# Routing of a batch placed inside the next batch's causal attention, with the masking, the return of the experts' rows and a projection rearranged

### What is the reference?

```python
probs = jax.nn.softmax(jnp.where(causal, scores, -1e9), axis=-1)        # 4 batches, 16 heads of 16, 512 x 512
x = x + jnp.einsum('bhqk,bkhd->bqhd', probs, v).reshape(B, T, 256) @ Wproj
flat = layernorm(x, ln2_g, ln2_b).reshape(-1, 256)                       # N = 2048 tokens
gates = softmax(flat @ Wgate)                                            # 8 experts
_, top_inds = top_k(gates, 2)
pos = cumsum(mask, axis=0) * mask - 1        # the token's seat in each queue; mask: the two chosen
exp_in = zeros((8, 512, 256)).at[e_flat, p_eff].set(flat[t_flat], mode='drop')
hmid = gelu(einsum('ecd,edf->ecf', exp_in, W1) + b1, approximate=False)  # 256 -> 1024
exp_out = einsum('ecf,efd->ecd', hmid, W2) + b2
moe = zeros((N, 256)).at[t_flat].add(exp_out[e_flat, p_g] * gate[:, None])
return x + moe
```

### What was edited?

- Causal attention and routing are one stage, `attend_and_route`. Projection, norm, gates, choice, seats and scatters of a batch are laid between the key tiles of the next batch's four groups (`routing_of`); those of the last batch follow behind its attention. Seats are counted on from batch to batch (`taken_before`).
- The diagonal blocks of the scores get no triangle by matmul; GpSimd sets the entries above the diagonal to zero after the exponentials (`select`), and the products with the values wait for that.
- The residual stream is stored to the output before the experts, and the experts' rows are added to it in DRAM by the indirect DMA itself (`compute_op=ALU.add`); `returned`, its zero fill, its reading back and the additions are gone. An expert's DMAs wait for those of the expert before.
- The weights of the first two experts are loaded within the attention stage, into the space of the stacked queries and keys of even batches.
- In the cross attention, turning and projection of the last batch's queries move from ahead of the attention into its first groups, and `wq` has a tile of its own.

The helpers for logits, choice, labels and addresses do what `experts` did, for one batch (128x32 instead of 128x128) in place of four.

```diff
-        returned = nc.dram_tensor("returned", (TOPK * N, D), F32).ap()
...
     def q_of(b):
-        return 3 + 2 * b
+        return 3 + 2 * b if b < B - 1 else turn_of(b)
...
+        def queries(b):
+            pe.wait_ge(*xt_ready(0, b + 1))
+            project(pe, ps, bank_pair(q_of(b)), wq, xnt[b % 2]).then_inc(*q_ps.up())
+        for b in range(B - 1):
+            turn_x(b)
             if b == 0:
...
+            if group == 1:
+                queries(B - 1)
             scores(group, 1)
             for b, half in outs(group):
...
-            sp.dma_start(returned.rearrange("(p a) n -> p a n", p=P), spread(zeros[:, 0:D], TOPK * N // P)).then_inc(zeroed.sem, 16)
...
+def routing_of(group, n):
+    b, phase = group // NG - 1, group % NG
+    return (b, phase, n) if b >= 0 else (-1, 0, 0)
...
+            b, phase, _ = routing_of(group, n)
+            if b >= 0:
+                if phase == 0 and n >= 6:
+                    take("out", b, n - 6)
...
+            sp.wait_ge(*score_ps(0, 2 * TT * NG * (B - 1)))
+            for a in range(2):
+                first.weights(sp, i, a, a)
...
+            def select(u):
+                lo = u % TT * P
+                for pair in range(2):
+                    seen = probs[:, u % 2, 2 * pair:2 * pair + 2, lo:lo + P]
+                    pool.wait_ge(*probs_ready(0, 2 * u + pair + 1))
+                    pool.affine_select(seen, seen, [[0, 2], [1, P]], ALU.is_ge, 0.0, base=0, channel_multiplier=-1).then_inc(*cut_off.up())
+            def keep(b):
+                pool.wait_ge(*added(0, 2 * (b + 1)))
+                pool.tensor_tensor(here(xs, b), here(xs, b), here(x1, b), ALU.add).then_inc(*kept.up())
+            def gain(b):
+                pool.wait_ge(*const_in(0, 1))
+                pool.wait_ge(*norm.done(b, TT))
+                pool.tensor_tensor(xn[:], xn[:], spread(ln2[:, 0, :], TT), ALU.mult).then_inc(*gained.up())
+            def offset(b):
+                pool.wait_ge(*gained(b, 1))
+                pool.wait_ge(*kept(0, b + 1))
+                pool.tensor_tensor(here(x1, b), xn[:], spread(ln2[:, 1, :], TT), ALU.add).then_inc(*h2_ready.up())
+            def scatter(b, n):
+                if b == 0 and n == 0:
+                    pool.wait_ge(*zeroed(0, 1))
+                pool.wait_ge(*rows_ready(b, 1))
+                pool.wait_ge(*labelled(b, 1))
+                for k in range(TOPK):
+                    pool.indirect_dma_start(queues, bass.IndirectOffsetOnAxis(to_row[:, b, k, n:n + 1], 0), rows[:, b * TT + n, :], None,
+                                            bounds_check=E * CAP - 1, oob_is_err=False).then_inc(first.scattered.sem, 16)
+            pool.memset(onesr[:], 1.0).then_inc(*ones_set.up())
+            pool.memset(taken_before[:], 0.0).then_inc(*ones_set.up())
             for a in range(2):
                 pool.memset(v1[a][:], 1.0).then_inc(*v_ones.up())
-            for n in range(2 * B):
-                b, half = divmod(n, 2)
-                here = slice(b * TT + 2 * half, b * TT + 2 * half + 2)
-                pool.wait_ge(*added(0, n + 1))
-                pool.tensor_tensor(xs[:, here, :], xs[:, here, :], x1[:, here, :], ALU.add).then_inc(*kept.up())
+            for u in range(tiles_all):
+                group, n = divmod(u, TT)
+                select(u)
+                b, phase, _ = routing_of(group, 2 * n)
+                if b >= 0:
+                    if phase == 1 and n == 0:
+                        keep(b)
+                    if phase == 1 and n == 1:
+                        norm.root(pool, b, neghalf)
+                    if phase == 2 and n == 0:
+                        gain(b)
+                    if phase == 2 and n == 1:
+                        offset(b)
+                    if phase == 0 and b:
+                        scatter(b - 1, n)
+            for n in range(2):
+                scatter(B - 2, n)
+            norm.root(pool, B - 1, neghalf)
+            for n in range(2, TT):
+                scatter(B - 2, n)
+            for n in range(TT):
+                scatter(B - 1, n)
...
-                    pe.matmul(ps[:, bank, lo:T], k6[b % 2][0:STACK + 2, h, lo:lo + P], q6[b % 2][0:STACK + 2, h, lo:T],
-                              start=True, stop=False, skip_group_check=True)
-                    m = pe.matmul(ps[:, bank, lo:lo + P], identb[:], first.trib[:, 1, :], start=False, stop=True, skip_group_check=True)
+                    m = pe.matmul(ps[:, bank, lo:T], k6[b % 2][0:STACK + 2, h, lo:lo + P], q6[b % 2][0:STACK + 2, h, lo:T],
+                                  start=True, stop=True, skip_group_check=True)
...
                 b, g, lo = group // NG, group % NG, kt * P
-                pe.wait_ge(*probs_ready(0, 2 * (u + 1)))
+                pe.wait_ge(*cut_off(0, 2 * (u + 1)))
...
+            def residual(b, half):
+                entry = at["out", b, half]
+                dve.wait_ge(*max_ps(0, entry + 1))
+                at_x = x1[:, b * TT + 2 * half:b * TT + 2 * half + 2, :]
+                dve.tensor_tensor(at_x, at_x, ps[:, 4 + entry % 2, :].rearrange("p (t d) -> p t d", t=2), ALU.add).then_inc(*max_done.up())
+                dve.wait_ge(*done(entry))
+                dve.sem_inc(*added.up())
...
+                    if b >= 0:
+                        if phase == 0 and n >= 6:
+                            residual(b, n - 6)
+                        if phase == 1 and n == 0:
+                            dve.wait_ge(*added(0, 2 * (b + 1)))
+                            norm.moments(dve, b)
+                        if phase == 3:
+                            if n == 1:
+                                dve.wait_ge(*const_in(0, 1))
+                                logits_less_peak(b)
+                            elif n == 3:
+                                softmax(b)
+                            elif n in (4, 5):
+                                candidates(n - 4)
+                                lowest(b, n - 4)
+                            elif n == 6:
+                                labels(b)
+                                places(b)
+                            elif n == 7:
+                                addresses(b)
+            b = B - 1
...
             finish(GROUPS - 1)
             for half in range(2):
-                residual(B - 1, half, half)
+                residual(b, half)
             dve.wait_ge(*added(0, 2 * B))
-
-
-def route_inputs(nc, sb, ps, ident, neghalf, h2, ln2, wgate, logits):
...
+            norm.moments(dve, b)
+            dve.tensor_tensor(here(xs, b), here(xs, b), here(x1, b), ALU.add).then_inc(*kept.up())
+            dve.wait_ge(*norm.done(b, TT))
+            dve.tensor_tensor(xn[:], xn[:], spread(ln2[:, 0, :], TT), ALU.mult).then_inc(*gained.up())
+            dve.wait_ge(*gained(b, 1))
+            dve.wait_ge(*kept(0, b + 1))
+            dve.tensor_tensor(here(x1, b), xn[:], spread(ln2[:, 1, :], TT), ALU.add).then_inc(*h2_ready.up())
+            logits_less_peak(b)
+            softmax(b)
+            for k in range(TOPK):
+                candidates(k)
+                lowest(b, k)
+            labels(b)
+            places(b)
+            addresses(b)
+            queue_lengths()
+def experts(nc, i, sb, ps, ident, first, y, queues, out):
...
             sp.wait_ge(*few_ready(0, 1))
             sp.wait_ge(*scattered(0, 1))
             for a in range(2):
                 inputs(a, a)
+            for b in range(B):
+                sp.dma_start(out[b].rearrange("(t p) d -> p t d", p=P), y[:, b * TT:(b + 1) * TT, :]).then_inc(stored.sem, 16)
             with sp.Fori(0, E // 2 - 1) as turn:
                 for a in range(2):
                     sp.wait_ge(*yo_ready[a](turn, 1))
-                    weights(2 * turn + 2 + a, a)
+                    first.weights(sp, i, 2 * turn + 2 + a, a)
                     inputs(2 * turn + 2 + a, a)
             for a in range(2):
                 sp.wait_ge(*yo_out[a](E // 2 - 1, 1))
-            for b in range(B):
-                for k in range(TOPK):
-                    sp.dma_start(back[k][:, b * TT:(b + 1) * TT, :],
-                                 returned[k * N + b * T:k * N + (b + 1) * T, :].rearrange("(t p) d -> p t d", p=P)).then_inc(back_in[b].sem, 16)
-            for b in range(B):
-                sp.wait_ge(*mixed(0, TOPK * (b + 1)))
-                sp.dma_start(out[b].rearrange("(t p) d -> p t d", p=P), y[:, b * TT:(b + 1) * TT, :]).then_inc(stored.sem, 16)
             sp.wait_ge(*stored(0, 1))
         @block.gpsimd
         def _(pool):
-            pool.wait_ge(*zeroed(0, 1))
-            pool.wait_ge(*rows_ready(0, 1))
-            pool.wait_ge(*labelled(0, 2))
-            for n in range(NT):
-                for k in range(TOPK):
-                    pool.indirect_dma_start(queues, bass.IndirectOffsetOnAxis(to_row[:, k, n:n + 1], 0), rows[:, n, :], None,
```

(70 more changed lines are left out.)

444 lines of the change are left out of this document (212 added, 232 removed).

### Where does the old version spend its time?

One profiled execution on the slowest core, in us unless ns is written; L12 is line 12 of the kernel. 1 busy time (PEld: TensorE's weight loads), 2 busy tenths in 40 slices (PEclk: granted clock), 3 DMA queues, 4 the chain that ended last, 5 costly groups with the idle time before them and its releaser, 6 DMA issues. The chain is left out here.

```text
span 947.0 us, 10940 instructions
## 1 busy us (share of the span) xinstructions
PE 688.2 (73%) x3982; PEld 440.7 (47%) x3983; DVE 483.5 (51%) x963; ACT 272.2 (29%) x376; POOL 156.9 (17%) x139
## 2 busy tenths in 40 slices
PE   6558999389999986488888888644304969788760
PEld 3325665256747663144444444344304656657450
DVE  5437887385699887567777676363200111101014
ACT  2214333163514334234444443311001212122100
POOL 1000000130142423100000101131372111111110
PEclk9669999799999999579999999955555988889895
DMA  7942000477001043232222100001511343341208
GB/s 207 251 113 68 3 3 3 186 238 260 1 1 67 11 151 113 95 93 68 69 68 69 35 2 1 1 1 58 173 56 52 123 141 120 112 146 58 85 11 277
DMA packets 61783, 85.01 MB, mean 90 GB/s; under 512 B 9587, under 2 KB 47347, under 8 KB 59934
## 3 DMA queue, kind: packets, MB, share of 16 engines
q1 hardware_dynamic: 55278, 75.61, 26.2%
q10 hardware_dynamic: 3376, 4.00, 1.4%
q0 software_dynamic: 3072, 4.67, 1.4%
HBM read 54.19 MB, written 25.74 MB: 84 GB/s over the span
## 5 line engine op out<-in xcount | busy, mean ns | idle before, releaser
L2307 DVE TENSOR_REDUCE mx_sb<-ps 128x1 f32<-128x384 f32 (+3 forms) x176 | 108.2, 641 | 51.9 <-PE ps L2200 49.6
L2295 ACT ACTIVATE probs_sb<-ps 128x1024 f32<-128x1024 f32 (+3 forms) x128 | 88.7, 703 | 115.2 <-PE ps L2220 113.4
L2640 ACT ACTIVATE hid_sb<-ps,b_sb 128x128 f32<-128x128 f32 (+1 forms) x64 | 33.7, 527 | 188.0 <-PE ps L2595 187.7
L2595 PE MATMUL ps<-xt_sb,w_sb 128*128 128x128 f32 (+1 forms) x256 | 79.7, 480 | 9.5 <-issue 8.0
L2706 DVE COPY xt_sb<-ps 128x1024 f32<-128x1024 f32 x8 | 9.8, 1225 | 140.6 <-PE ps L2584 140.6
L2602 PE MATMUL ps<-w_sb,hid_sb 128*128 128x256 f32 x320 | 75.4, 397 | 0.9 <-ACT hid_sb L2640 0.9
L2602 PEld LDWEIGHTS ps<-w_sb,hid_sb 128*128 128x128 f32 x320 | 63.7, 202 | 11.3 <-issue 1.7
L2595 PEld LDWEIGHTS ps<-xt_sb,w_sb 128*128 128x128 f32 x256 | 46.9, 230 | 41.0 <-issue 40.1
L2584 PE MATMUL ps<-ident_sb,x_sb 128*128 128x128 f32 x64 | 12.0, 350 | 68.5 <-DMA x_sb<-queues 68.5
L2563 POOL DMA_INDIRECT returned<-yo_sb,home_sb x32 | 31.1, 973 | 176.4 <-DVE yo_sb L2723 102.2
L2198 PE MATMUL ps<-k6d_sb,q6d_sb 96*128 96x128 bf16 (+3 forms) x128 | 39.4, 347 | 27.1 <-PEq L62 19.9
(11 more groups left out here) (227 smaller groups left out, 1351.1 us busy)
## 6 DMA issues: line engine op xcount, KB each, us to landing
w_sb<-in_w SPq DMA_DIRECT2D x16, 1024.0 KB
parts_dram<-parts_sb SPq DMA_DIRECT2D x24, 256.0 KB, 2.2
q_sb<-parts_sb SPq DMA_DIRECT2D x18, 256.0 KB, 7.5
queues<-zeros_sb SPq DMA_DIRECT2D x1, 4352.0 KB, 17.4
x_sb<-queues SPq DMA_DIRECT2D x8, 544.0 KB, 8.3
returned<-zeros_sb SPq DMA_DIRECT2D x1, 4096.0 KB, 27.3
band_sb<-linear_dram SPq DMA_DIRECT2D x3, 1024.0 KB, 13.8
k6d_sb<-parts_dram SPq DMA_DIRECT2D x24, 128.0 KB, 2.6
```

The lines of the kernel that those rows point to most:

```text
L2295: act.activation(probs[:, u % 2, 2 * pair:2 * pair + 2, lo:T], ps[:, 2 * pair:2 * pair + 2, lo:T], ACT.Exp, scale=DH ** -0.5).then_inc(*pr ...
L2307: dve.tensor_reduce(mx[:, group % NG, column:column + (len(items) - 1) * apart + 1:apart], ps[:, 4 + entry % 2, 0:len(items) * (k1 - k0)]. ...
L2595: m = pe.matmul(ps[:, 2 + f % 2, 0:n], w1[:, a, c, f * P:(f + 1) * P], xt[:, a, c, 0:n], start=c == 0, stop=c == DC - 1)
L2640: act.activation(hid[:, a, f, 0:n], ps[:, 2 + f % 2, 0:n], ACT.Gelu, bias=b1[:, a, f:f + 1]).then_inc(*hid_ready[a].up())
```

### What were the times without the change?

| what | before |
| --- | --- |
| median of 3 runs | 947.95 us (947.54 to 950.05) |
| the profiled execution, own time | 948.82 us |
| its span in the profile | 947.0 us |
| busy: TensorE matmul | 688.2 us (73%) |
| busy: VectorE | 483.5 us (51%) |
| busy: ScalarE | 272.2 us (29%) |
| busy: GpSimd | 156.9 us (17%) |

### What happened to the run time?

The edit saved 5.3% of the run time.

The kernel after takes 898.51 us (median of 3 runs, 896.78 to 902.2) against 947.95 us: a ratio of 0.9474 (95% interval 0.9452 to 0.9497), so 49 us faster. That is 46 us above the forecast of 853 us and outside its range. The profiled execution, the slowest of the three (902.2 us), has a span of 900.5 us (before 947.0).

A forecast was written before the change was run, and what follows sets the result against it. The prediction took the causal attention to be bound by TensorE and the row maxima VectorE takes behind it. Its gains, 8 + 63 + 18 + 6 = 95 us, gave 853 us, with a range of 828 to 882 us.

The forecast's parts named there:

- the chain that stays for the last batch: Between attention and first expert's rows: about 118 us shrink to 55 us for one batch of four, saving 63 us.
- The end: After the last expert's output is scaled: 27.6 us become about 9 with the scatter adding into the output, saving 18 us.
- the start: Cross attention's last queries moved later, and one zero fill less: put at 6 us of gain.
- the attention stage: Causal attention: masking products leave TensorE, VectorE and GpSimd get new work; only 8 us of gain out of 51.
- 10 us of new work a batch for VectorE: Causal attention: VectorE gets about 10 us of norm and choice for each of three batches.
- 38.8 us of VectorE's waiting: Causal attention of the kernel before: VectorE waited 38.8 us for the products of the row maxima.
- 3.5 us in 3.2: Causal attention: beside a pair of scatters GpSimd needs over 3.5 us in a key tile that lasts 3.2 us.
- the price of the masking products: Causal attention of the kernel before: the masking products of the scores alone held TensorE for 51.1 us.
- The rival named ahead of the result: Causal attention: selections cost several times the estimate, 64 tiles at 5 us give back 115 us, about 960 us; slower 0.03.
- the 0.5 estimated: Causal attention: a GpSimd selection was estimated by width at 0.5 us.
- the forecast's own row: The profile row the selection's estimate came from: a GpSimd pass over 128x512 took 1.26 us.

### Why the kernel became faster, and by 46 us less than forecast

**The main cause of the gain.** Norm, choice and scatters of three batches left the stretch behind the attention, where nothing was left to run beside them: from the last exponential to the first expert's rows it fell from 118.6 to 52.1 us. The forecast counted the chain that stays for the last batch piece by piece (55 us), which gave 63 of the 66.5 us. The pieces came close too: projection and norm up to the logits took 26.2 us (25 forecast), choice and seats 8.4 (12), scatters with their landing and the barrier 13.7 (14), the load 3.9 (4). This term is read from the two traces; no run took the move alone.

**The end and the start.** Adding the experts' rows in DRAM took 15.9 us off the end where 18 were forecast: behind the last scaled output 11.7 us are left, not 9. The start gave 7.1 us for 6. The experts took 1.5 us more. These too are read from the two traces.

**The main cause of the miss: the attention stage.** The forecast gave it 8 us of gain; it became 41.4 us longer (194.3 to 235.7). The 8 us were written down beside the effects, and not worked out from them. Three steps of the forecast failed.

First, the moved work was given no price. The forecast named 10 us of new work a batch for VectorE beside 38.8 us of VectorE's waiting; for the products that TensorE gets it had no term, and none for TensorE's clock. Waiting time was not room: with 28.2 us of useless filler on VectorE the old kernel took 973.0 us instead of 949.0, and VectorE's 41 us of idle time were still there (42.6). VectorE waits for TensorE's products, and TensorE for the two banks that VectorE's maxima empty. In the profiled execution of that run the stage grew by 31.7 us: TensorE waited 11.5 us longer, and the same 1523 products kept it busy 20.2 us longer, as its granted clock fell from 0.99 to 0.89.

In the change itself, with masking by TensorE again and no selections, the stage was 216.5 us, 22.2 more than before. Of these, 3.4 are longer waiting of TensorE and 18.8 are longer busy time (186.0 against 167.2 us), with 102 products more and a clock of 0.96. Busy time multiplied by the granted clock gives an estimate of what the products take at full clock: 178.6 us against 165.5, so about 13 of the 22.2 us are the moved products themselves. The choice was the dearest piece: without it within the attention the stage was 25.7 us shorter, 8.6 us a batch, beside 12.0 us where it stands alone behind the attention (first product of the logits to the addresses). By this measure less than a third of it is hidden.

Second, GpSimd was counted by how much it has to do in a tile (3.5 us in 3.2), not by the order in which it does it. With masking by TensorE again and all else as changed, the kernel took 880.6 us, 18 us less than as changed, with a stage of 216.5 us. So of the 41.4 us, 22.2 come with the moved work, and 19.2 with the selections beside it. The selections alone are harmless: in the old kernel they made the stage 6.0 us shorter (943.7 against 950.5 us in all), though they lie between exponentials and products. And with GpSimd's long passes taken out of the changed kernel, the stage is 220.5 us with the selections and 226.3 without (the latter in a single run): again they gain, 5.8 us. So it is selections and passes together that cost.

What the trace shows of the way: the selections hold back GpSimd's passes of 2.4 us in its program; the passes then fall on VectorE's own operations (two of 16 divisions took 2.58 us instead of 0.42, three operations on 128x4 took 1.41 instead of 0.17), the turned rows come late, TensorE waits for maxima up to 3.5 us in one place, and its granted clock is 0.87 instead of 0.96. The four groups of heads over which a batch's routing is laid say the same: of the loss of 19 us nearly all is in those that have passes (7.0 us in that of the addition and moments, 11.8 in that of gain and offset; 3.1 in that of the choice, and a gain of 2.5 elsewhere); taking the passes of gain and offset out, with selections left, shortened theirs from 49.0 to 35.7 us; and where the selections were gone already, it changed nothing (37.2 and 36.5). The 7.0 us are less sure, since taking that pass out put its addition on VectorE, where it cost as much (44.3 us for those groups, 43.9 as changed).

Third, the price of the masking products was taken from the sum of their durations, 51.1 us. Those overlap with the products around them: without them TensorE's busy time fell by 13.6 us and the stage by 6.0. So even the gain from which the other effects were to be taken off was not there. That 6.0 lies near the 8 forecast for the whole stage is chance.

**The rival named ahead of the result** was a selection costing several times its estimate, with all tiles at 5 us (960 us in all; its own 115 us on top of 853 give 968). A selection took 0.41 us, less than the 0.5 estimated (by width the forecast's own row gives 0.63), and groups without routing became faster (49.0 to 43.5 us for four). The loss was not in every tile but in the groups that hold routing.

**What stays open.** No run moved VectorE's part of the work without TensorE's, so how the 22.2 us split between the two is only estimated. The 22.2 us are also net of a gain: the old kernel's TensorE waits 11.0 us for the newest maximum ahead of turning the maxima, and the new order of waits, a part of the change that its list doesn't name, avoids that. It was not isolated; it fits the 3.8 us by which groups without routing are faster with masking by TensorE too (49.0 to 45.2). How the 19.2 us split between waits and clock can only be estimated. The mean granted clocks (0.87 as changed, 0.96 with masking by TensorE, 0.99 before) put TensorE at the lower of its two levels, 1.2 GHz, for about 61, 17 and 4 us of the stage; half of that is lost at most, so the clock accounts for up to 22 us between the first two, TensorE's waiting for 16.3, and 254 products fewer work the other way. With the filler on VectorE as the only change the clock fell too, so a lower clock can follow from waits alone.

### What carries over to other kernels?

Idle time of an engine within a loop of in-order engines is not room: put a small filler of the planned length there and time it before moving work in, and read from its trace both the waits and the clock of the busiest engine. Price the moved work on every engine that gets a part of it. Moving a serial stretch into such a loop pays by the difference of the two prices, here 66.5 us taken out behind for 22.2 put in, and 41.4 with the selections. A cheap operation may still be dear by what it makes wait behind it in its engine's program; look at where the long instructions of that engine land once it is there. And a group's summed matmul time isn't what its removal gives: here 51.1 us listed, 6.0 gained.

### What did the runs show of the hardware?

- A pass of GpSimd over two SBUF tiles can hold an operation of VectorE on SBUF until it ends: two 128x256 divisions that started 0.06 us behind such a pass took 2.58 us instead of 0.42, and three 128x4 operations 1.41 us instead of 0.17. It doesn't hold every one: 128x256 moments that ran beside passes took 0.40 us, as elsewhere, and maxima read from PSUM kept their mean (641 ns in both stages). In the other order it is the pass that waits: where a division had started 0.08 us ahead, it took its 0.42 us and the pass 2.58 us instead of 2.36. The Trainium skill, "SBUF — State Buffer", section "Who interferes with whom", says that VectorE and GpSimd share one pair of ports, that a VectorE instruction with two SBUF inputs contends with a GpSimd instruction that reads SBUF, that (said there of VectorE's two-port modes) whoever issues first gets the pair for the whole instruction, and that reductions do not contend. The trace agrees for the divisions; for reductions it shows only those that read PSUM.
- An indirect scatter that adds in DRAM holds GpSimd for 1.55 us against 0.97 for one that writes, and the software queue carried 6144 packets for 4.68 MB instead of 3072 for 4.67 MB. The last one was issued by 896.7 us and the program ended at 900.5 us. Among the experts GpSimd stood idle 163.8 us ahead of these scatters, and the experts' stretch was 1.5 us longer. The rows, before and after:

```profile
L2563 POOL DMA_INDIRECT returned<-yo_sb,home_sb x32 | 31.1, 973 | 176.4 <-DVE yo_sb L2723 102.2
```

```profile
L2777 POOL DMA_INDIRECT out<-yo_sb,home_sb x32 | 49.5, 1548 | 163.8 <-DVE yo_sb L2877 92.6
```

- TensorE's granted clock fell with the waits put into the loop: 0.99 before, 0.89 with a filler on VectorE as the only change, 0.87 in the kernel after. It moves between two levels, 1.2 and 2.4 GHz. In the run with the filler, products of 128x128 took 313 ns in a stretch at a granted clock of 0.50 (447.8 to 457.7 us) and 220 ns in one at 1.00 (459 to 478 us):

```profile
L2202 PE MATMUL ps<-trib_sb,identb_sb 128*128 128x128 bf16 x10 | 2.8, 313 | 0.0
```

```profile
L2202 PE MATMUL ps<-trib_sb,identb_sb 128*128 128x128 bf16 x20 | 4.0, 220 | 0.0
```
